# Attention, routing and experts on one core: key maxima by differences, a first batch taken whole, seven weight buffers for the last

### What is the reference?

```python
x = L0_attn_x
xn = _layernorm(x, axis=-1)
s = _L0_attn_ref(xn, ...)
g = _silu(_L0_ffn_ref(xn, ...))
x = x + s * g
...
h = _layernorm(x, ln1_g, ln1_b)
qkv = h @ w_qkv + b_qkv
q, k, v = jnp.split(qkv, 3, axis=-1)
scores = jnp.einsum('bqhd,bkhd->bhqk', q, k) / np.sqrt(DK)
attn = jax.nn.softmax(scores, axis=-1)
o = jnp.einsum('bhqk,bkhd->bqhd', attn, v).reshape(B, S, D)
x = x + o @ w_o + b_o
h = _layernorm(x, ln2_g, ln2_b).reshape(B * S, D)
logits = h @ gate_w + gate_b
topv, topi = jax.lax.top_k(logits, TOPK)
gw = jax.nn.softmax(topv, axis=-1)
ew = jnp.sum(jax.nn.one_hot(topi, E, dtype=h.dtype) * gw[..., None], axis=1)
hid = jax.nn.relu(jnp.einsum('td,edf->etf', h, W1) + b1[:, None, :])
out_e = jnp.einsum('etf,efd->etd', hid, W2) + b2[:, None, :]
moe = jnp.einsum('etd,te->td', out_e, ew)
return x + moe.reshape(B, S, D)
```

### What does the change do?

The row maximum over 1,024 keys becomes a maximum over 512: TensorE multiplies the queries with the differences of the second half of the keys and the first (a third set of three bf16 parts, written to DRAM and loaded behind the keys), ScalarE writes the ReLU of that to SBUF, TensorE multiplies the queries with the first half of the keys, and VectorE adds the two and takes the maximum in one operation for each head. The number of these matmuls is as before. The operand buffers for pairs go from four to three. In the first batch the norms of all eight tiles run as one chain, ahead of the set-up of the weights and without a wait for the constants, and VectorE splits the keys and their differences while GpSimd splits the queries. In the last batch the experts' weights go through seven pairs of buffers, four of which lie in the buffer of the exponentials, free by then; the first loads stand behind the choice of the owners instead of behind the whole routing. The last step of a batch (SiLU, products, store) runs in two halves. GpSimd's tree sums run in place. All tables of positions are new (those of scores, weights, linear branch, routing and experts are left out below, and so are the moves of set-up tiles into buffers that are free at that time).

```diff
-BUFS = 4
+BUFS = 3
...
+LAST_W_BUFS = W_BUFS + 4
...
-MAXIMA = 2 * TILES
+MAXIMA = TILES
...
-MAXIMA_AT = (-1.738, -0.206, 0.361, 0.493, 0.716, 1.179, 1.705, 2.292, 2.807, 3.263, 3.375, 3.893, 5.080, 5.097,
-    5.341, 5.909)
...
+DIFFER_AT = (-1.572, 0.004, 0.928, 2.051, 2.999, 4.058, 4.702, 4.942)
+MAXIMA_AT = (-0.402, 0.397, 1.501, 2.237, 3.589, 4.201, 4.721, 5.631)
...
+def weight_buffers():
+
+    held, used, out = {}, {}, []
+    for n in range(B * SLOTS):
+        at = n % W_BUFS if n < (B - 1) * SLOTS else (n - (B - 1) * SLOTS) % LAST_W_BUFS
+        out.append((at, used.get(at, 0), held.get(at, -1)))
+        held[at] = n
+        used[at] = used.get(at, 0) + 1
+    return tuple(out)
+
+
+WEIGHTS_IN = weight_buffers()
...
 def head():
 
+    for n in range(len(NORMS_AT)):
+        yield (NORMS, 0, n)
+    yield (LOAD_X, 2, 0)
     for j in range(4):
         yield (SETUP, 0, j)
     yield (UNIT, 0, 0)
-    for hp in range(2):
-        for n in range(len(NORMS_AT)):
-            yield (NORMS, hp, n)
-        yield (LOAD_X, hp + 1, 0)
-        yield (TURN_X, hp, 0)
-        yield (QUERIES, hp, 0)
-        yield (CUT, 0, hp)
-        yield (KEYS, hp, 0)
-        yield (CUT, 1, hp)
-        yield (VALUE, hp, 0)
-        yield (WRITE_PARTS, 0, hp)
-        yield (WRITE_PARTS, 1, hp)
-        yield (UNIT, 0, 0)
+    yield (TURN_X, 0, 0)
+    yield (TURN_X, 1, 0)
+    yield (QUERIES, 0, 0)
+    yield (CUT, 0, 0)
+    yield (KEYS, 0, 0)
+    yield (CUT, 1, 0)
+    yield (WRITE_PARTS, 1, 0)
+    yield (QUERIES, 1, 0)
+    yield (CUT, 0, 1)
+    yield (WRITE_PARTS, 0, 0)
+    yield (KEYS, 1, 0)
+    yield (CUT, 1, 1)
+    yield (CUT, 2, 1)
+    yield (VALUE, 0, 0)
+    yield (VALUE, 1, 0)
+    yield (WRITE_PARTS, 1, 1)
+    yield (WRITE_PARTS, 2, 1)
+    yield (WRITE_PARTS, 0, 1)
+    yield (UNIT, 0, 0)
     yield (VALUES, 0, 0)
     yield (LOAD_PAIR, 0, 0)
     yield (LOAD_PAIR, 1, 0)
     for m in range(MAXIMA):
+        yield (DIFFER, 0, m)
...
-        scattered = after + ROUTE_AT[-1][2]
+        ahead = W_BUFS if b < B - 1 else LAST_W_BUFS
         for q in range(ROW_BUFS):
-            yield scattered + 0.01, (LOAD_TILES, SLOT_PAIRS * b + q, 0)
-        for n in range(W_BUFS):
-            yield scattered + 0.02, (LOAD_EXPERT, SLOTS * b + n, 0)
+            yield after + ROUTE_AT[SCATTERED][2] + 0.01, (LOAD_TILES, SLOT_PAIRS * b + q, 0)
+        for n in range(ahead):
+            yield after + ROUTE_AT[OWNED][2] + 0.01, (LOAD_EXPERT, SLOTS * b + n, 0)
...
+        for n in range(LAST_W_BUFS - W_BUFS):
+            w1_buf.append(ebuf[:, n // 2, 2 * n % 4, :])
+            w2_buf.append(ebuf[:, n // 2, 2 * n % 4 + 1, :].rearrange("p (c d) -> p c d", c=FC))
...
             def load_pair(pi):
                 r = pi % BUFS
                 for w in range(2):
                     sp.wait_ge(parts_out[w], 2 * WRITES * (pi // PAIRS + 1))
-                need(sp, o_out, pi - 3)
+                sp.wait_ge(parts_out[2], WRITES * (pi // PAIRS + 1))
+                need(sp, o_out, pi - 2)
                 for w, buf in enumerate((qs[r], ks[r])):
                     for hd in range(2):
-                        sp.dma_start(buf[64 * hd:64 * hd + QK_ROWS, :], scratch[w, pi * 2 + hd])\
+                        sp.dma_start(buf[64 * hd:64 * hd + QK_ROWS, 0:T], scratch[w, pi * 2 + hd])\
                             .then_inc(pair_loaded[r], 16)
+                for hd in range(2):
+                    sp.dma_start(ks[r][64 * hd:64 * hd + QK_ROWS, T:T + HALF], scratch_d[pi * 2 + hd])\
+                        .then_inc(pair_loaded[r], 16)
...
-                before = n - W_BUFS
+                at, _, before = WEIGHTS_IN[n]
                 sp.wait_ge(owner_ready, b + 1)
                 if before >= 0:
                     sp.wait_ge(freed["y_ready"], SLOT_PAIRS * (before // SLOTS) + before % SLOTS // 2 + 1)
+                elif at >= W_BUFS:
+                    sp.wait_ge(e_used, UNITS * TILES)
                 e = sp.value_load(owner[0:1, b % 2, i:i + 1], min_val=0, max_val=EXPERTS - 1)
-                sp.dma_start(w1_buf[n % W_BUFS][:, :], w1_dram[bass.ds(e * D, D), :]).then_inc(w_loaded[n % W_BUFS], 16)
-                sp.dma_start(w2_buf[n % W_BUFS][:, :, :], w2_dram[bass.ds(e, 1)].rearrange("a p c d -> p (a c) d"))\
-                    .then_inc(w_loaded[n % W_BUFS], 16)
+                sp.dma_start(w1_buf[at][:, :], w1_dram[bass.ds(e * D, D), :]).then_inc(w_loaded[at], 16)
+                sp.dma_start(w2_buf[at][:, :, :], w2_dram[bass.ds(e, 1)].rearrange("a p c d -> p (a c) d"))\
+                    .then_inc(w_loaded[at], 16)
...
+            def final(b, h):
+                half, at = slice(h * HT, (h + 1) * HT), 4 * b + 2 * h
+                gate = sg_e[:, half, :]
+                pool.wait_ge(sg_ready, TILES * b + HT * (h + 1))
+                pool.tensor_tensor(gate, acc[:, b % 2, half, :], gate, ALU.mult).then_inc(fin_step, 1)
+                pool.wait_ge(fin_step, at + 1)
+                pool.wait_ge(s_ready, TILES * b + HT * (h + 1))
+                pool.tensor_tensor(gate, gate, s_all[:, b % 2, half, :], ALU.mult).then_inc(fin_step, 1)
+                pool.wait_ge(fin_step, at + 2)
                 pool.wait_ge(fin_loaded, b * 16 + 16)
-                pool.tensor_tensor(fin[:, :, :], fin[:, :, :], sg_e[:, :, :], ALU.add).then_inc(fin_done, 1)
+                pool.tensor_tensor(fin[:, half, :], fin[:, half, :], gate, ALU.add).then_inc(fin_done, 1)
...
-                elif stage == CUT:
+                elif stage == CUT and (j >= 2 or i == 0):
...
+                elif stage == DIFFER:
+                    bank = job.take(act)
+                    need(act, freed["max_read"], MAXIMA * i + j)
+                    act.activation(diff[:, :, :], bank[:, 0:2 * HALF].rearrange("p (a n) -> p a n", a=2), ACT.Relu)\
+                        .then_inc(freed["diff_read"], 1)
...
             def norms(hp, n):
-                b, half = hp // 2, hp % 2
+
+                b, first = hp // 2, hp % 2 * HT
+                tiles = HT if hp else TILES
+                source, normed = (xin, xh) if hp else (xin_0, xh_0)
+                outer, both = rs3[:, 0:tiles], rs3[:, tiles:3 * tiles]
+                outer_var, both_var = var3[:, 0:tiles], var3[:, tiles:3 * tiles]
                 if n == 0:
-                    dve.wait_ge(x_loaded, hp * 16 + 16)
-                    for t in range(HT):
-                        ins = nc.vector.bn_stats(bn6[:, t, :], xin[:, t, :])
+                    dve.wait_ge(x_loaded, hp * 16 + tiles // HT * 16)
+                    for t in range(tiles):
...
+            def cut_keys(w, half):
+
+                dve.wait_ge(freed["qkf_ready"], 2 * half + 2)
+                if w == 2:
+                    link(nc.vector.tensor_tensor(k_rest, qk_f[:, 2, :], qk_f[:, 1, :], ALU.subtract))
+                whole = k_rest if w == 2 else qk_f[:, 1 + half, :]
+                need(dve, parts_out[w], 16 * len(K_PARTS) * (half if w == 1 else 0))
+                link(nc.vector.tensor_copy(parts[:, w, 0, :], whole))
+                link(nc.vector.tensor_tensor(k_rest, whole, parts[:, w, 0, :], ALU.subtract))
+                link(nc.vector.tensor_copy(parts[:, w, 1, :], k_rest))
+                nc.vector.tensor_tensor(parts[:, w, 2, :], k_rest, parts[:, w, 1, :], ALU.subtract)\
+                    .then_inc(parts_ready[w], 1)
+                if w == 1 and half:
+                    dve.wait_ge(parts_ready[1], 2)
...
-                link(nc.vector.tensor_tensor(mtop[:, :, :], mx[:, 0], mx[:, 1], ALU.max))
...
-            dve.wait_ge(ld_w, 16 * N_LOADS)
-            dve.wait_ge(pool_const, 2)
...
                 elif stage == MAXIMUM:
-                    bank = job.take(dve)
-                    nc.vector.tensor_reduce(mx[:, j % 2, :, j // 2], bank[:, 0:2 * HALF].rearrange("p (a n) -> p a n", a=2), X_AXIS,
-                                            ALU.max).then_inc(freed["max_read"], 1)
+                    if i == 0 and j == 0:
+                        dve.wait_ge(pool_const, 2)
+                    bank = job.take(dve)
+                    dve.wait_ge(freed["diff_read"], MAXIMA * i + j + 1)
+                    for hd in range(2):
+                        ins = nc.vector.tensor_tensor_reduce(diff[:, hd, :], bank[:, hd * HALF:(hd + 1) * HALF],
+                                                             diff[:, hd, :], 1.0, LOWEST, ALU.add, ALU.max,
+                                                             mtop[:, hd, j:j + 1])
+                    ins.then_inc(freed["max_read"], 1)
...
-                elif stage == MAXIMUM:
-                    r, t, kk = i % BUFS, j // 2, j % 2
-                    if j == 0:
-                        pe.wait_ge(pair_loaded[r], 64 * (i // BUFS + 1))
+                elif stage in (DIFFER, MAXIMUM):
+                    r, at = i % BUFS, T if stage == DIFFER else 0
+                    if i == 0 and j == 0:
```

(77 more changed lines are left out.)

204 lines of the change are left out of this document (103 added, 101 removed), and 8 rows, old and new, of the table EXPERTS_AT.

### Where does the old version spend its time?

The page is one execution under the profiler, slowest core; times in us unless marked ns, Lnnn a source line. Parts: engine busy times, 40 slices in busy tenths (PEclk is TensorE's granted clock), DMA queues, the critical chain, the costliest instruction groups (busy, mean ns, idle before and its releaser), DMA issues.

```text
span 1649.9 us, 24253 instructions
## 1 busy us (share of the span) xinstructions
PE 1284.8 (78%) x7825; PEld 609.3 (37%) x7825; DVE 1205.7 (73%) x2712; ACT 780.6 (47%) x1857; POOL 540.9 (33%) x667
## 2 busy tenths in 40 slices
PE   2268888877998999777989999768999994567760
PEld 1011212233444444333444444233444452446650
DVE  3478898888887877888878877988777745833433
ACT  0036565743555666433656566424666662023320
POOL 5300102115241423526132423536222226553335
PEclk9568899987899999877899999867999998578885
DMA  2300012000323232102242321102222121034321
GB/s 66 102 10 21 13 53 65 20 11 26 94 83 111 57 107 68 50 11 61 74 116 75 96 86 49 45 10 90 85 66 86 60 62 40 23 106 121 96 80 33
DMA packets 131761, 104.32 MB, mean 63 GB/s; under 512 B 12419, under 2 KB 111668, under 8 KB 131636
## 3 DMA queue, kind: packets, MB, share of 16 engines
q1 hardware_dynamic: 127540, 94.37, 19.7%
q0 software_dynamic: 4096, 8.40, 1.7%
HBM read 75.85 MB, written 26.48 MB: 62 GB/s over the span
## 4 chain that ended last, share of the span: by engine, by line
PE 41%; DVE 32%; POOL 6%; issue 6%; DMA 6%; ACT 5%; SPq 4%; POOLq 0%; DVEq 0%; ACTq 0%
PE psum L1271 39%; DVE mx L1091 14%; DMA w_buf<-in_L_ffn_W_dram 3%; ACT ebuf L818 2%; POOL y_rows L718 2%; DMA qs<-mrows 1%; ACT hid L845 1%; SPq L552 1%; DVE prod L968 1%; DVE prodr L968 1%; POOL z_rows L707 1%; DVE den L1155 1%; POOL parts L733 1%; DVE rtmp L919 1%; DMA qk_parts<-parts 1%
## 5 line engine op out<-in xcount | busy, mean ns | idle before, releaser
L1091 DVE TENSOR_REDUCE mx<-psum 128x2 f32<-128x1024 f32 x512 | 611.7, 1220 | 124.1 <-PE psum L1271 117.7
L818 ACT ACTIVATE ebuf<-psum 128x512 f32<-128x512 f32 x1024 | 544.5, 605 | 320.7 <-PE psum L1271 317.6
L1271 PE MATMUL psum<-ks,qs 48*128 48x512 bf16 x1024 | 231.9, 424 | 87.2 <-DVE mx L1091 33.0
L1271 PE MATMUL psum<-ebuf,vbuf 128*32 128x512 f32 x2048 | 298.7, 661 | 0.0
L1271 PE MATMUL psum<-qs,ks 51*128 51x512 bf16 x1024 | 254.0, 413 | 34.3 <-ACT ebuf L818 17.9
L1271 PEld LDWEIGHTS psum<-qs,ks 51*128 51x128 bf16 x1024 | 64.8, 95 | 257.8 <-ACT ebuf L818 165.8
L845 ACT ACTIVATE hid<-psum,b_tile 128x128 f32<-128x128 f32 x368 | 104.9, 368 | 99.7 <-PE psum L1271 99.7
L765 POOL TENSOR_TENSOR tree<-prod 128x512 f32<-128x512 f32 x32 | 40.6, 1268 | 339.5 <-DVE prod L968 339.4
L1271 PE MATMUL psum<-ht,w_buf 128*128 128x128 f32 x736 | 111.6, 299 | 28.3 <-DMA w_buf<-in_L_ffn_W_dram 23.5
L1271 PEld LDWEIGHTS psum<-ks,qs 48*128 48x128 bf16 x1024 | 52.6, 95 | 204.5 <-DVE mx L1091 94.9
L1271 PEld LDWEIGHTS psum<-ht,w_buf 128*128 128x128 f32 x736 | 97.1, 205 | 50.8 <-issue 31.8
(11 more groups left out here) (227 smaller groups left out, 1762.3 us busy)
## 6 DMA issues: line engine op xcount, KB each, us to landing
w_buf<-in_L_ffn_W_dram SPq DMA_DIRECT2D x184, 256.0 KB, 3.0
qk_parts<-parts SPq DMA_DIRECT2D x96, 128.0 KB, 2.4
qs<-qk_parts SPq DMA_DIRECT2D x64, 96.0 KB, 2.3
ks<-qk_parts SPq DMA_DIRECT2D x64, 96.0 KB, 2.3
rows_in<-z_rows SPq DMA_DIRECT2D x44, 128.0 KB, 2.1
y_rows_dram<-rows_out SPq DMA_DIRECT2D x44, 128.0 KB, 1.8
xin<-in_L_attn_x_dram SPq DMA_DIRECT2D x8, 256.0 KB, 2.6
fin<-in_L_attn_x_dram SPq DMA_DIRECT2D x4, 512.0 KB
```

What stands on the lines that cost most here:

```text
L818: act.activation(ebuf[:, g % 2, 2 * half + hd, :], score[n % SCORE_BANKS][:, :], ACT.Exp, scale=ATT_SCALE).then_inc(exp_done, 1)
L1091: nc.vector.tensor_reduce(mx[:, j % 2, :, j // 2], bank[:, 0:2 * HALF].rearrange("p (a n) -> p a n", a=2), X_AXIS, ALU.max).then_inc(freed ...
L1271: return pe.matmul(dst, lhsT, rhs, start=first, stop=last, **kw)
```

### How long did it take before?

| | before |
|---|---|
| time, median of 3 | 1650.38 us |
| profiled execution, its own time | 1651.64 us |
| its span in the trace | 1649.9 us |
| granted TensorE clock, mean | 0.871 |
| busy: PE / DVE / ACT / POOL | 1284.8 / 1205.7 / 780.6 / 540.9 us |
| PE, DVE, ACT busy in 0 to 83 us (head) | 18.88, 34.24, 0.00 us |
| PE busy in 330 to 1370 us, four windows added | 911.7 of 1040 us |
| PE, DVE, ACT busy in 1500 to 1650 us (end) | 79.26, 55.29, 35.27 us |

### Faster or slower?

Faster: a run takes 3.6% less time than it did.

The changed kernel takes 1592.37 us (median of four runs, 1588.01 to 1596.66), against 1650.89 us for the kernel before, run beside it: a ratio of 0.9641, 95% interval 0.9615 to 0.9666, so 58.5 us or 3.5% faster.

A forecast was written before the change was run, and what follows sets the result against it. It took TensorE as the body's fullest engine, with ScalarE becoming fullest in 83 to 330 us. Gains of 10 + 30 + 20 + 28 = 88 us took 1650 us to 1562, range 1510 to 1612.

The forecast's parts named there:

- the sum of 88 us: Whole kernel: gains of 10, 30, 20 and 28 us added up, taking 1650 us to 1562.
- 10 us were forecast for the first batch: 83 to 330 us, eight pairs: VectorE falls from 209 to about 140 us, ScalarE becomes fullest; about 10 us come out.
- 30 for the later batches: 330 to 1370 us: TensorE's own work stays; of its roughly 130 us of idle time 30 come back.
- 20 for the head: Head: second chain of norms goes, first runs beside the constants, less wider operations and key-difference handling; net 20 us.
- 28 for the tail: Tail: 24 us from expert weights loaded ahead through seven buffers and 4 us from finishing in halves.
- The forecast gave the buffers 24 us: Tail: expert-weight loads hold 33 us of the last 320; with seven buffers they start ahead, 24 us back.
- 4 us from finishing in halves: Tail: running the finish in two halves was to bring 4 us.
- 218 us of ScalarE work in 247 us: 83 to 330 us: ScalarE's busy time rises from 147 to about 218 of 247 us, making it the fullest engine.
- that serial pair: Body: ReLU and maximum in series on a single buffer, about 2 us for each of eight tiles, in a 40 us unit.
- 13 us had been put on the second chain: Head: the second chain of norms, from 40.15 to 53.3 us, goes, 13 us.
- the wider operations and the split, write and load of the key difference: Head: costs set against the norms' gain, without a size of their own; net 20 us gained.
- The rival for a slower kernel: Maxima: add-and-maximum at 1.2 us instead of 0.7, some 3 us more per each of 32 pairs, 1,665 us; slower 0.05.

### Why was the prediction right in direction and 30 us too good?

**The time.** Forecast were 1562 us and a range of 1510 to 1612; measured were 1592.4 us against 1650.9 (ratio 0.9641, interval 0.9615 to 0.9666). The direction and the range held; the sum of 88 us was half again the measured 58.5 us. It came that near partly by luck. By stage, in the profiled executions, 10 us were forecast for the first batch and 25 were lost, 30 for the later batches and 30 came, 20 for the head and 11 came, 28 for the tail and 48 came: the misses of the first batch (35 us) and of the tail (20 us) work against each other.

**The main cause of the gain is the tail, and there the seven weight buffers of the last batch.** Of the 63.6 us between the two profiled executions 47.8 lie behind unit 32, where only the last batch's linear branch, routing and experts are left. With three buffers again and all else as changed, the kernel took 1629.3 us (ratio 0.9882), and this stretch took 270.2 us instead of 230.2. How large the buffers' share is depends on the order around them (the positions, the first loads behind the choice of the owners, the finish in halves): the same buffers in the kernel before brought 22 us (1626.2, ratio 0.9868), and the stretch went from 278.0 to 254.7 us. So the buffers alone bring 23 us of the tail, the new order alone 8, and 17 come only from both.

The forecast gave the buffers 24 us, from the 33 us that landing weights had in the chain of the last 320 us. That is what they bring in the old order. What it had at nothing is the new order in the tail, except for 4 us from finishing in halves, and what the two do together. It also counted neither SyncE's issues of those loads nor the clock: with three buffers in the new order TensorE ran the expert stage's 630 matmuls in 108.3 us at a mean granted clock of 0.84, with seven in 90.8 us at 0.98, which is 17.5 us. From the last output of the experts to the end it was 50.0 us before and 47.9 after; what of this the finish in halves did was not tried alone.

**The first batch was expected to gain 10 us and lost 25.** The softmax attention runs in 32 units, eight to a batch; the head ends when the first turned maxima reach ScalarE. From there to the end of unit 8 it took 222.2 us before and 247.7 after. The step that failed was to reckon a stretch by its fullest engine: 218 us of ScalarE work in 247 us looked as if it left room. The stretch was also taken too long. It ran from 83 to 330 us, but ScalarE has nothing to do until 99.1 us, and unit 8 ends at 321.3. In the 222.2 us between them ScalarE was busy 138.7 us, and the 71 us more of the forecast would have made about 210 of 222.

The room that was left did not help, because the ReLU stands in ScalarE's one line of instructions between the exponentials: each takes 1.04 us, during which no score bank comes free for TensorE. In units 2 to 8 the weight loads' waits for exponentials grew from 71.5 to 85.7 us, the matmuls' from 8.3 to 21.2 us, TensorE's idle time from 31.4 to 41.3 us, and its busy time for the same 967 matmuls from 161.9 to 174.2 us, as the mean clock fell from 0.92 to 0.86. The Trainium skill, "TensorE: Matmul & The Clock Gate", in the table at its head, calls the queues of ScalarE and VectorE strictly first in, first out. The timelines here agree: an exponential that stands behind a ReLU starts only as the ReLU ends (at 151.71 us behind a ReLU from 150.81 to 151.87). With a ReLU of 210 ns instead of 1,036 the kernel took 1545.3 us, and units 2 to 8 186.8 us instead of 215.5.

A second cost is the single buffer between ReLU and maximum: with two, the kernel took 1577.3 us and units 2 to 8 206.3 us. The forecast had named that serial pair ("about 2 us for each of eight tiles") and given it no price in the first batch.

**The later batches gained the forecast 30 us.** Units 9 to 32 went from 1050.6 to 1020.5 us. Most of it is TensorE's idle time, as forecast: 130 us before and 106 after, while its busy time fell from 920.5 to 914.1 us. ReLUs cost little here, since with the short ReLU units 17 to 32 took only 8 us less. That the figure came out exactly is luck in part: with the old form of the maxima in the new order these units took 1078.4 us, 28 more than in the kernel before, so the 30 us are what is left of a larger gain by the form and a loss by the order.

**Together the attention stretch stood still.** It took 1272.8 us before and 1268.2 after, although VectorE was relieved of 282 us. VectorE's relief and the new order are worth 51 us (1272.8 to 1222.0 with the ReLU nearly free), and the ReLU takes 46 of them back. What stays open is the share of the order itself. The old form of the maxima in the new order took 1638.3 us, with 1308.5 us for the attention stretch, 36 more than in its own order. So, with the new order given, the new form is worth 46 us, no less than the 37 to 40 of the buffers; but the order was made for it, and the shares of form, order and buffers do not add up to the 58.5 us. A part of the first sixteen units' 19.6 us may so belong to the new positions or to the three operand buffers; the old form took 588.6 us there in the new order, the new form 590.0, and going back to it in the first batch alone gave 1585.3 us, a gain inside the uncertainty. Splitting positions from buffers was not tried.

**The head gained 11 us, not 20.** One chain of norms beside the constants was right, and the norms end 28.6 us earlier (24.7 instead of 53.3 us), where 13 us had been put on the second chain. But what the forecast set against it (the wider operations and the split, write and load of the key difference) was sized too small: 15.3 us more between the norms and the first product for a maximum, and 2.1 us more in the first unit's maxima.

**The rival for a slower kernel** was an add-and-maximum at 1.2 us. It took 688 ns for 512 columns, as the plain products of that width did, and a further 83 ns to read the accumulator out. The 1,665 us that the forecast gave this rival do not follow from its terms: 3 us for each of 32 pairs are 96 us, and less 20 at the head and 28 at the tail that makes about 1,698.

### What carries over to other kernels?

Before moving work from a full engine to one with room, look at what that engine's queue hands to others: in the first batch an operation of 1 us between exponentials of 0.6 us that free TensorE's banks cost more than VectorE's relief brought, at a ScalarE that was busy 80% of the stretch. The waits of the kernel before give a hint: in units 2 to 8 TensorE's weight loads waited 71.5 us for exponentials and only 27.0 us for the maxima, in units 9 to 32 107.0 and 120.1 us, and the later units are where the change paid. Price such a move stage by stage, since the same ReLU cost 38 us in the first sixteen units and 8 in the last.

When loads stand in the chain, their landing is a start for an estimate and not a bound: it was 30 us of the expert stage with three buffers in the new order, where seven bring 40 us, as SyncE's issues and the clock that the stopping TensorE loses come on top. In the old order the landing was 19.3% of 138.5 us, 27 us, and seven buffers brought 22.

### What did the runs show of the hardware?

- The granted clock is part of any change of waits. In units 2 to 8 the same 967 matmuls took 161.9 us at a mean clock of 0.92, 174.2 at 0.86 and 156.2 at 0.94, in the kernels before, after and with the short ReLU; TensorE was idle 31.4, 41.3 and 30.6 us in these stretches, so the clock was lowest where it stood still most.
- Where a stretch of low clock fell was not fixed by the instructions here. The kernel before and the one with only the seven buffers added run the same instructions up to unit 32; units 2 to 8 took 193.2 and 199.8 us, yet unit 16 ended at 669.5 and 670.1 us. The windows show the low clock in different places:

```profile
258.00:328.00 70.00, 58.63 (x379) 16.09 (x383) 58.11 (x91) 48.69 (x100) 12.48 (x17) 1.00 0.16 46
328.00:400.00 72.00, 59.38 (x315) 24.62 (x307) 57.80 (x155) 28.03 (x61) 20.31 (x23) 0.79 0.04 13
```

```profile
258.00:328.00 70.00, 61.62 (x353) 14.46 (x349) 53.48 (x80) 43.69 (x88) 11.54 (x13) 0.85 0.15 41
328.00:400.00 72.00, 59.00 (x336) 25.07 (x337) 60.98 (x165) 32.85 (x71) 18.27 (x23) 0.86 0.05 16
```

  The first fence is the kernel before, the second the one with seven buffers. So a difference of 6 us in units 2 to 8 of one trace is no finding here; the 22.3 and 28.7 us above are well beyond it, the 9.2 us of the two buffers for differences are not by much and rest on the kernel's time.
- ScalarE's time grew evenly with the columns: 210 ns for 32 (ReLU), 613 ns for 512 (exponential) and 1,036 ns for 1,024 (ReLU), that is 0.84 and 0.83 ns for each further column. The Trainium skill, "ScalarE: Activation LUTs", under "Step-by-step: what each stage is for", gives 0.833 ns per element for any function; the trace agrees.
- VectorE's add-and-maximum of two operands took 688 ns for 512 columns with one operand in SBUF as f32, and 689 ns with that operand in bf16: the narrower type brought nothing.
